# Mask-product matmuls of TensorE ahead of two waits in a two-layer transformer kernel

**Profiler page.** How to read it: one execution, slowest core, us unless ns; L and a number is a source line. 1 busy time by engine, 2 the same in 40 slices (tenths; PEclk the granted TensorE clock), 3 DMA queues, 4 the chain that set the end, 5 groups by cost and what they waited for, 6 DMA issues and landing times. The chain is left out here.

```text
span 4025.5 us, 81682 instructions
## 1 busy us (share of the span) xinstructions
PE 3383.6 (84%) x30905; PEld 2026.9 (50%) x30905; DVE 2432.8 (60%) x5900; ACT 1990.4 (49%) x4715; POOL 1350.7 (34%) x1647
## 2 busy tenths in 40 slices
PE   6368789897799878998898978998799988999787
PEld 3235544465446544465545644465444654455444
DVE  6754767457663766547573675637674476736662
ACT  5213454645364553555455553655545553655544
POOL 4123442234422433224422443234422344224311
PEclk8579888999999988998889988999899988999888
DMA  7210230002400123102400024001220024000220
GB/s 238 85 37 14 56 105 29 16 13 65 112 16 26 32 58 88 28 13 56 110 25 14 22 56 112 17 24 50 78 62 16 13 64 112 16 26 17 65 69 7
DMA packets 233601, 207.37 MB, mean 52 GB/s; under 512 B 13776, under 2 KB 214224, under 8 KB 233176
## 3 DMA queue, kind: packets, MB, share of 16 engines
q1 hardware_dynamic: 229168, 192.61, 17.3%
q0 software_dynamic: 3328, 8.39, 0.7%
q10 hardware_dynamic: 720, 1.15, 0.1%
HBM read 123.83 MB, written 77.69 MB: 50 GB/s over the span
## 5 line engine op out<-in xcount | busy, mean ns | idle before, releaser
L2437 ACT ACTIVATE arena<-pb 128x512 f32<-128x512 f32 (+3 forms) x1536 | 664.1, 493 | 237.2 <-PE pb L1619 231.4
L2517 POOL TENSOR_TENSOR arena<-arena,small 128x512 f32<-128x512 f32 x256 | 288.1, 1128 | 497.1 <-DVE small L1796 495.5
L2240 ACT ACTIVATE arena<-arena,small 128x256 f32<-128x256 f32 x512 | 255.8, 500 | 375.1 <-DVE small L1779 374.7
L1619 PE MATMUL pb<-arena 98*32 98x512 bf16 (+3 forms) x4608 | 400.7, 343 | 39.0 <-ACT arena L2437 19.0
L2676 POOL TENSOR_SCALAR_AFFINE_SELECT arena<-arena 128x256 f32<-128x256 f32 x512 | 215.9, 425 | 561.9 <-ACT arena L2437 559.2
L1637 PE MATMUL pb<-arena,v 128*17 128x512 f32 (+3 forms) x3072 | 375.9, 495 | 21.1 <-POOL arena L2676 12.0
L1577 PE MATMUL pb<-arena 96*32 96x128 bf16 (+5 forms) x5280 | 359.8, 277 | 31.2 <-DVE arena L2093 10.3
L1779 DVE CUSTOM_DVE_ANT_0 arena<-pb,wmask 128x256 f32<-128x256 f32 x512 | 195.8, 419 | 218.3 <-PE pb L1313 211.2
L1577 PEld LDWEIGHTS pb<-arena 96*32 96x32 bf16 (+1 forms) x5280 | 187.1, 101 | 201.4 <-issue 63.7
L1313 PE MATMUL pb<-arena 128*128 128x256 f32 x1024 | 283.2, 402 | 5.0 <-issue 2.8
L1290 PE MATMUL pb<-hTf,wqkv 128*128 128x512 f32 (+1 forms) x640 | 246.3, 537 | 23.8 <-DVE hTf L1748 13.0
(11 more groups left out here) (346 smaller groups left out, 7263.1 us busy)
## 6 DMA issues: line engine op xcount, KB each, us to landing
arena<-split_q SPq DMA_DIRECT2D x64, 384.0 KB, 5.7
arena<-split_k SPq DMA_DIRECT2D x24, 768.0 KB, 6.7
split_q<-arena SPq DMA_DIRECT2D x64, 192.0 KB, 2.3
split_q<-arena SPq DMA_DIRECT2D x96, 128.0 KB, 2.0
split_k<-arena SPq DMA_DIRECT2D x64, 192.0 KB, 2.4
split_k<-arena SPq DMA_DIRECT2D x96, 128.0 KB, 2.1
arena<-split_k SPq DMA_DIRECT2D x24, 384.0 KB, 6.0
xn<-h_d SPq DMA_DIRECT2D x8, 1024.0 KB, 9.9
```

The lines of the kernel that those rows point to most:

```text
L1619: mm = t.matmul(bank[bk][r:r + 32, 0:w_], ka[slot(c, g)][0:KA, h, kt_ * P + r:kt_ * P + r + 32], qa[slot(c, g)][0:KA, h, q0:NH], start=Tru ...
L2240: ins = s.activation(pm[n % 3][:, j], sm[n % 2][:, j], ACT.Exp, bias=nmx[:, 2 * sl + j:2 * sl + j + 1], scale=-1.0, accum_out=sml[:, 2 * s ...
L2437: s.activation(pp[pn % 4][:, h % 2, 0:w_], bank[n % 3][:, 0:w_], ACT.Exp).then_inc(a_exp1, 1)
L2517: g.tensor_tensor(pm[n % 3], pm[n % 3], rcl[:, 2 * sl:2 * sl + 2].unsqueeze(2).broadcast_to([P, 2, 2 * P]), ALU.mult).then_inc(p_norm0, 1)
```

**Starting point.**

| what | us |
|---|---|
| median of 3 runs (lowest to highest) | 4031.28 (4029.88 to 4032.38) |
| the profiled execution's own time | 4027.47 |
| its span in the profile | 4025.5 |
| TensorE busy in the span | 3383.6 (84%) |
| VectorE busy | 2432.8 (60%) |
| ScalarE busy | 1990.4 (49%) |
| GpSimd busy | 1350.7 (34%) |

**Task.**

```python
# layer 0: h = layernorm(x)*(1+ca)+sa; x += ga * (windowed attention + routed "heavy" attention)(h)
#          h = layernorm(x)*(1+cb)+sb; x += gb * small MLP(h)
# layer 1, attention: 16 heads of 16
q = layernorm(q, q_gamma, q_beta); k = layernorm(k, k_gamma, k_beta)     # per head, then rope
scores = scale * jnp.einsum('bhqd,bhkd->bhqk', q, k)
mask = jnp.tril(jnp.ones((S, S), dtype=bool))
attn = jax.nn.softmax(jnp.where(mask, scores, -jnp.inf), axis=-1)
x = x + ga * (jnp.einsum('bhqk,bhkd->bhqd', attn, v).reshape(B, S, D) @ Wo.T + bo)
# layer 1, MLP with binarized weights
h = layernorm(x) * (1 + cb) + sb
x = x + gb * (gelu(h @ bw1.T + b1) @ bw2.T + b2)
```

**Patch.** Before two of TensorE's waits, in the first half of each batch (c = 0), the program issues products of `identb` with the broadcast `cmask`, 128 x 128 by 128 x 512 in bf16, into the bank that the next real product overwrites: 20 of them before the first `fill` waits for its group's load, and 12 before the first transposes of `norm_half` wait for the rows. No one reads their results.

```diff
 AHEAD = (6, 10)
+BUSY_FILLS, BUSY_NORM = 20, 12
 LAST_FILLS = ((1, 5, 9), (4, 13, 21))
...
                         bk = banks[k % len(banks)]
                         for w in left[bk]:
                             t.wait_ge(*w)
+                        if k == 0 and c == 0:
+                            for _ in range(BUSY_NORM):
+                                t.matmul(bank[bk], identb[:, :], cmask[:, :].unsqueeze(1).broadcast_to([P, TH, P]), start=True, stop=True)
                         t.wait_ge(n_out, TH * (H + 1))
                         for i in range(TH):
                             mm = t.transpose(bank[bk][:, i * P:(i + 1) * P], xn2m[:, i, k * P:(k + 1) * P], ident[:, :])
...
                         bk = max_bank() if no is None else FIRST_BANKS[no // 2 % 2][no % 2]
                         for w in left[bk]:
                             t.wait_ge(*w)
+                        if no == 0 and c == 0:
+                            for _ in range(BUSY_FILLS):
+                                t.matmul(bank[bk], identb[:, :], cmask[:, :].unsqueeze(1).broadcast_to([P, TH, P]), start=True, stop=True)
                         t.wait_ge(slot_in[slot(c, g)], group_loaded(b, c, g))
```

**Effect.** The edit hardly moved the run time (-0.4%).

| what | before | with the change |
|---|---|---|
| median of 6 runs, us (lowest to highest) | 4030.42 (4026.27 to 4032.38) | 4012.74 (4007.58 to 4021.97) |
| the profiled execution's span, us | 4025.5 | 4008.9 |
| mean clock granted to TensorE over the span | 0.908 | 0.921 |

The ratio of the times is 0.996, with a 95% interval of 0.9946 to 0.9973: 16 us faster, 11 to 22 by the interval. The added lines move the rest down: L1582 before is now L1589, L1577 is L1584, L1474 is L1478, L1715 is L1722.

What follows compares the result with a forecast made beforehand. The prediction put both waits on the path, since TensorE issues in order and is the fullest engine. Gains of 1.5 and 0.8 us over eight batches make 18 us, 15 kept: 4016 us, range 3996 to 4034.

Steps and rivals of the forecast that it cites:

- The products fit into the waits at full clock: Before both TensorE waits: 20 products last 4.4 of 7 us, 12 last 2.6 of 4.3, delaying nothing if started at full clock.
- the way to the other side: At both waits: products at the lower clock, 0.44 us each, outlast them by 1.8 and 1.0 us; 4053 us; slower had chance 0.10.
- The first wait ends at full clock: Behind the load's wait: TensorE's 10.72 us of work shrink to about half; at most 2.3 us come out, 1.5 taken.
- VectorE limits what can come out: Behind the load's wait: VectorE was busy for 9.71 of 12 us, so at most 2.3 us a batch can be gained.
- Behind the second wait 0.8 us a batch: Behind the rows' wait: 5.22 us at 0.57 could become 3.0; of the 2.2 us, 0.8 taken, as the clock may drop again.
- Eight batches times 2.3 us are 18 us: Whole kernel: both places are on the path; later waits on other engines take some back, leaving 15 us.

**Why the prediction was right in sign and size, and where its terms were off.**

The prediction was 4016 us, with 3996 to 4034; measured were 4012.7.

The main cause is as it was forecast: TensorE's clock behind its two waits, the one for the first group's load ahead of the attention and the one for the normalized rows ahead of the second MLP. Before the change the 12 us behind the load's wait ran at 0.50 to 0.78 of full clock and the 8 us behind the rows' wait at 0.50 to 0.57, batch by batch, with means of 0.58 and 0.53; with the change these are 0.53 to 0.86 and 0.68 to 0.82, with means of 0.70 and 0.76. That TensorE must be busy for it was shown by issuing just as many products with a quarter of the columns: the clock behind both waits stayed low, and the kernel took 4029.7 us against 4029.7 before. Each half of the change alone raised the clock behind its own wait only, and took 7.7 and 7.3 us off, each known to some 4 us; the whole change took off 16.

Step by step:

- *The products fit into the waits at full clock (4.4 of 7 us, 2.6 of 4.3).* Ahead of the load they took 4.48 us and left 2.4 to 3.2 us idle, in seven of the eight batches. Ahead of the rows they took 2.75 us in all eight and left 1.6 us idle, 1.0 in the last. In the first batch the step failed: the wait there was 4.9 us before the change and not 7, and the clock was at its lower level when the 20 products began. They lasted 6.99 us, outlasted the load, and the first fill came 1.8 us later against the end of the stage before it. That is the way to the other side that the prediction named, in one batch of eight. It is not fixed by the schedule: with the products ahead of the load alone, where the program up to this place is the same, they began at full clock, took 4.48 us and ended 0.7 us before the load.
- *The first wait ends at full clock, and behind it 10.72 us of TensorE's work shrink to about half; 1.5 us a batch.* This term was too large. The first real fills do run at full clock in all eight batches, 0.22 us apart, but in three of the seven later ones the clock fell again within about 1.2 us of the wait's end, and in the second batch TensorE's busy time in the 12 us stayed at 10.86. The stretch from the first fill to the first scores fell from 146.1 to 139.3 us between the two traces, 0.85 us a batch. One trace is not enough for this figure. In the three traces where the wait stays idle (before, the products ahead of the rows alone, the narrow ones) the stretch took 146.1, 150.8 and 151.2 us; in the three with wide products ahead of the load (the change, those alone, 30 in place of 20) 139.3, 141.4 and 138.0. The means differ by 9.8 us, 1.2 a batch. The clock of the first 4 us goes with it: 0.50 or 0.51 in the mean of the eight batches with an idle wait, 0.80 to 1.00 with the products.
- *VectorE limits what can come out.* The traces agree, and the limit was tighter than it was priced: with 30 products instead of 20 the first 4 us ran at full clock in every batch, in seven of them TensorE was busy for only 2.55 or 2.56 of these and waited for VectorE, VectorE was busy for 9.8 to 10.0 of the 12, and the kernel was no faster than with 20 (4015.5 us, 0.9964 of before against 0.996). No run made VectorE faster, so the limit is read from the waits and was not tested by itself.
- *Behind the second wait 0.8 us a batch, since the clock may fall between the transposes and the MLP's products.* The first part came so: the transposes took 1.09 us at full clock where they had taken 1.22 to 1.94. After another 2.4 us of idleness the MLP's first products in most batches came 0.43 us apart, the spacing of the lower clock; in the second batch the clock fell 0.2 us after they had begun. The stretch from the transposes to the first product that waits for a GELU fell from 66.9 to 62.7 us, 0.5 us a batch; three traces without wide products there (66.9, 68.1, 67.7) and three with them (62.7, 62.4, 61.5) differ by 5.4 us in the mean, 0.7 a batch.
- *Eight batches times 2.3 us are 18 us, of which later waits take back 3.* By the six traces the two stretches gave 9.8 + 5.4 = 15 us instead of 18, and the time fell by 16 us (11 to 22): what the two places lost in length the launch lost too, as was forecast of places on the path. So no loss to later waits is seen, but one of 3 us cannot be excluded either. That the sum came so near is in part luck: both terms were too large, and the 3 us taken off for later waits made up for it. Between the traces of before and of the change alone, the two stretches gave 6.8 + 4.2 = 11 us where the spans differ by 16.6. The other 5.6 us lie in stretches that the change does not touch, and there single batches differ by 4 to 5 us between traces in both directions: from the MLP's wait for a GELU to the last work before the next load, one batch took 360.3 us before and 354.8 after, the next 356.0 and 359.4. What part of that follows from the change was not settled; the run-to-run range with the change is 14 us.

The spacing of the products could also have been read from the Trainium skill, "TensorE: Matmul & The Clock Gate", Part 1, "Wait — 56ns, not 53.3ns?": back-to-back starts of 512-column products lie 215.7 ns apart at the 2.4 GHz level and 426.7 ns at the 1.2 GHz level. This case's trace agrees: 4.1 us over 19 starts is 216 ns, and the MLP's first products of the second batch came 0.43 us apart at a granted clock of 0.50.

**What to carry to other kernels.**

Idle time of TensorE can cost more than itself. Look at the granted clock of the stretch behind each long wait, and if it is at the lower level, price a filler by what the engine next in line lets through, not by the halved TensorE time: here VectorE was busy for 9.7 of 12 us, half of TensorE's 10.7 us would have been 5.4 a batch, and 1.2 came out. What counts in the filler is that it keeps TensorE busy: 20 narrow products, done in 1.3 us, gave nothing together with 12 of 0.8 us, and the 20 wide ones of 4.5 us alone gave 7.7 us over the kernel. Filling the last 2 us of the wait as well brought no gain that could be measured. Where the engine enters the wait at the lower clock, the same filler lasts longer and can outlast the wait, as it did in the first batch. And a stretch of a few us is to be read from several traces: the same one, with the same idle wait, differed by 5 us in the sum of the eight batches between traces.

**What the runs showed of the hardware.**

A wait that ends at full clock does not guarantee full clock behind it. With 2.4 to 3.2 us idle behind the 20 products, the clock of the first 4 us after the wait was either 1.00 (four of the seven later batches) or 0.60 to 0.65 (three); batches with 2.50 and 2.61 us idle kept it and one with 2.57 us did not. With 30 products, which left 0.3 to 0.8 us idle or none, these 4 us ran at 1.00 in all eight. Nor does the wait always end at full clock: with the 20 products ahead of the load alone, one of eight waits, with 3.06 us idle, ended at the lower level, and the 4 us behind it ran at 0.50. Here are the 4 us of the second and the fourth batch of the changed kernel (columns as above):

```profile
957.44:961.44 4.00, 3.51 (x24) 2.08 (x24) 2.80 (x4) 0.60 (x1) 0.00 (x0) 0.64 1.12 226
1884.56:1888.56 4.00, 2.56 (x24) 1.60 (x24) 2.80 (x4) 0.60 (x1) 0.00 (x0) 1.00 1.12 241
```

The same 24 matmuls take 3.51 us of TensorE's time in one and 2.56 us in the other, and VectorE does 2.80 us of work in both: in this stretch the clock that was lost hardly reached the next engine.
